# An f32 MoE kernel: the logits banks emptied by ScalarE first, VectorE trees over batches, 512-column combine products, and written-out loops

## The edit

In dispatch, ScalarE copies each logits bank to SBUF as soon as it is complete, tile t+1 ahead of the exponential of tile t, and the copy frees the bank. VectorE works on the copy; its maximum and its sum over batches become trees of three elementwise steps (4, 2 and 1 batches of 128 columns). In combine, the two parts of y lie side by side, so `hi` takes one product of 512 columns in place of two of 256, and VectorE adds the right half to the left (`add_low`). The loops of the first stage, of dispatch and of combine are written out, all but one of GpSimd in combine.

```diff
-        body(0, False)
-        with eng.Fori(1, CHUNKS) as c:
-            body(c, True)
+        for c in range(CHUNKS):
+            body(c, c > 0)
...
+            def tree(step, src, half, out, op):
+                step.done(dve.tensor_tensor(half[:, :, :], src[:, 0:B // 2, :], src[:, B // 2:B, :], op))
+                step.wait()
+                step.done(dve.tensor_tensor(half[:, 0:B // 4, :], half[:, 0:B // 4, :], half[:, B // 4:B // 2, :], op))
+                step.wait()
+                step.done(dve.tensor_tensor(out[:, :], half[:, 0, :], half[:, 1, :], op))
...
-                    dve.wait_ge(ring_ready[slot], ONE + uses + 1)
-                    step.done(dve.tensor_reduce(batch_max[:, :], ring[slot][:, :, :].rearrange("p b n -> p n b"), AX.X, ALU.max))
+                    dve.wait_ge(ring_used[slot], ONE + uses + 1)
+                    mine = kept[t % NKEPT][:, :, :]
+                    tree(step, mine, half_max, batch_max, ALU.max)
...
-                    step.done(dve.tensor_reduce(total[:, :], buf(t).rearrange("p b n -> p n b"), AX.X, ALU.add))
+                    tree(step, buf(t), half_sum, total, ALU.add)
...
                 def keep(c, t):
-                    slot, _ = use(c, "L", t)
-                    act.wait_ge(logits_read, ONE + MT * c + t + 1)
+                    slot, uses = use(c, "L", t)
+                    act.wait_ge(ring_ready[slot], ONE + uses + 1)
...
                 def body(c, before):
+                    keep(c, 0)
                     for t in range(MT):
+                        if t + 1 < MT:
+                            keep(c, t + 1)
                         act.wait_ge(shifted, ONE + MT * c + t + 1)
                         act.activation(probs[t % NPROB][:, :, :], probs[t % NPROB][:, :, :], ACT.Exp).then_inc(exp_ready, 1)
-                        keep(c, t)
                         if before and t == 1:
                             slots_away(c - 1)
...
+                def add_low(b, t):
...
+                    dve.wait_ge(half_ready, ONE + n + 1)
+                    part = h[t // NT][:, t % NT, :]
+                    dve.scalar_tensor_tensor(out=part, in0=o_ps[t % 2][:, E:2 * E], scalar=inverse[:, t % NROW:t % NROW + 1], in1=part,
+                                             op0=ALU.mult, op1=ALU.add).then_inc(h_ready, 1)
...
-                        for p, q in ((hi, y_hi), (hi, y_lo), (lo, y_hi)):
-                            ins = pe.matmul(o_ps[t % 2][:, 0:E], p[s][:, c, :], q[k][:, at, :],
-                                            start=(at == 0 and p is hi and q is y_hi), stop=(at == CHUNKS - 1 and p is lo))
+                        pe.matmul(o_ps[t % 2][:, :], hi[s][:, c, :], y_both[k][:, at, :, :].rearrange("p i e -> p (i e)"),
+                                  start=(at == 0), stop=(at == CHUNKS - 1), skip_group_check=True)
+                        ins = pe.matmul(o_ps[t % 2][:, 0:E], lo[s][:, c, :], y_both[k][:, at, 0, :],
+                                        start=False, stop=(at == CHUNKS - 1), skip_group_check=True)
```

More of the change, by code:

```diff
@@ L147, in rounds @@
 def rounds(eng, body, total, per, extra=0):
[L151 to L155, removed]
+    for u in range(total - per):
+        body(u, u % per, u // per)
     for j in range(per + extra):
@@ L1071, in dispatch_and_experts @@
         y_sb = sb("y_sb", [P, PER, SIDES, E])
-        kept = [sb(f"kept{i}", [P, B, P]) for i in range(2)]
+        NKEPT = 2
+        kept = [sb(f"kept{i}", [P, B, P]) for i in range(NKEPT)]
+        half_max, half_sum = sb("half_max", [P, B // 2, P]), sb("half_sum", [P, B // 2, P])
         ring = [ps(f"ring{i}", [P, B, P]) for i in range(2)]
@@ L1084, in dispatch_and_experts @@
         logits_read = sem("logits_read")
-        logits_stored = sems("logits_stored", 2)
+        logits_stored = sems("logits_stored", NKEPT)
         dve_step = sem("dve_step")
@@ L1134, in store_logits @@
                     sp.wait_ge(ring_used[slot], ONE + n + 1)
-                    sp.dma_start(logits_out[:, t * P:(t + 1) * P, bass.ds(c * P, P)].rearrange("b p n -> p b n"), kept[t % 2][:, :, :]
-                                 ).then_inc(logits_stored[t % 2], 16)
+                    sp.dma_start(logits_out[:, t * P:(t + 1) * P, bass.ds(c * P, P)].rearrange("b p n -> p b n"), kept[t % NKEPT][:, :, :]
+                                 ).then_inc(logits_stored[t % NKEPT], 16)
                 STORE_AT = 5
@@ L1151, in _ @@
                 sp.wait_ge(y_stored, ONE + 16 * STORES * CHUNKS)
-                for i in range(2):
-                    sp.wait_ge(logits_stored[i], ONE + 16 * CHUNKS * MT // 2)
+                for i in range(NKEPT):
+                    sp.wait_ge(logits_stored[i], ONE + 16 * CHUNKS * MT // NKEPT)
             @block.vector
             def _(dve):
-                PER_CHUNK = 3 * MT
+                PER_CHUNK = 7 * MT
                 buf = lambda t: probs[t % NPROB][:, :, :]
+                def tree(step, src, half, out, op):
[4 more added lines that the diff above has]
+                    step.done(dve.tensor_tensor(out[:, :], half[:, 0, :], half[:, 1, :], op))
                 def logits(c, t, step):
+                    n = MT * c + t
                     slot, uses = use(c, "L", t)
-                    dve.wait_ge(ring_ready[slot], ONE + uses + 1)
+                    dve.wait_ge(ring_used[slot], ONE + uses + 1)
+                    mine = kept[t % NKEPT][:, :, :]
                     step.wait()
-                    step.done(dve.tensor_reduce(batch_max[:, :], ring[slot][:, :, :].rearrange("p b n -> p n b"), AX.X, ALU.max))
-                    n = MT * c + t
+                    tree(step, mine, half_max, batch_max, ALU.max)
                     if not (isinstance(c, int) and c == 0 and t < NPROB):
@@ L1170, in logits @@
                     step.wait()
[L1171 to L1175, removed]
+                    dve.tensor_tensor(buf(t), mine, batch_max[:, :].unsqueeze(1).to_broadcast([P, B, P]), ALU.subtract).then_inc(shifted, 1)
+                    dve.wait_ge(logits_read, ONE + n)
+                    step.done(dve.tensor_reduce(step_max[:, :], mine, AX.X, ALU.max))
+                    step.wait()
+                    dve.tensor_tensor(row_max[:, t, :], row_max[:, t, :], step_max[:, :], ALU.max).then_inc(logits_read, 1)
                 def sums(c, t, step):
@@ L1224, in keep @@
                 def keep(c, t):
-                    slot, _ = use(c, "L", t)
-                    act.wait_ge(logits_read, ONE + MT * c + t + 1)
-                    if not (isinstance(c, int) and c == 0 and t < 2):
-                        act.wait_ge(logits_stored[t % 2], ONE + 16 * (c * (MT // 2) + t // 2))
-                    act.activation(kept[t % 2][:, :, :], ring[slot][:, :, :], ACT.Copy).then_inc(ring_used[slot], 1)
+                    slot, uses = use(c, "L", t)
+                    act.wait_ge(ring_ready[slot], ONE + uses + 1)
+                    if not (isinstance(c, int) and c == 0 and t < NKEPT):
+                        act.wait_ge(logits_read, ONE + MT * c + t - NKEPT + 1)
+                        act.wait_ge(logits_stored[t % NKEPT], ONE + 16 * (c * (MT // NKEPT) + t // NKEPT))
+                    act.activation(kept[t % NKEPT][:, :, :], ring[slot][:, :, :], ACT.Copy).then_inc(ring_used[slot], 1)
                 def body(c, before):
+                    keep(c, 0)
                     for t in range(MT):
+                        if t + 1 < MT:
+                            keep(c, t + 1)
                         act.wait_ge(shifted, ONE + MT * c + t + 1)
                         act.activation(probs[t % NPROB][:, :, :], probs[t % NPROB][:, :, :], ACT.Exp).then_inc(exp_ready, 1)
-                        keep(c, t)
                         if before and t == 1:
@@ L1252, in body @@
                                            inverse[t % 2][:, :].unsqueeze(1).to_broadcast([P, B, P]), ALU.mult).then_inc(probs_ready, 1)
-                body(0, False)
-                with pool.Fori(1, CHUNKS) as c:
-                    body(c, True)
+                for c in range(CHUNKS):
+                    body(c, c > 0)
             @block.tensor
@@ L1345, in combine @@
         y_raw = [sb(f"y_raw{i}", [P, GROUP, E]) for i in range(2)]
-        y_hi = [sb(f"y_hi{i}", [P, CHUNKS, E], F32R) for i in range(2)]
-        y_lo = [sb(f"y_lo{i}", [P, CHUNKS, E], F32R) for i in range(2)]
+        y_both = [sb(f"y_both{i}", [P, CHUNKS, 2, E], F32R) for i in range(2)]
         x1_sb = [sb(f"x1{i}", [P, NT, E]) for i in range(HALVES)]
@@ L1363, in combine @@
         x1_ready, o_stored = sems("x1_ready", HALVES), sems("o_stored", HALVES)
-        h_ready = sem("h_ready")
+        half_ready, h_ready = sem("half_ready"), sem("h_ready")
         ve_ready, rstd_ready, hn_ready, out_ready = sem("ve_ready"), sem("rstd_ready"), sem("hn_ready"), sem("out_ready")
@@ L1369, in batches @@
         def batches(eng, body):
[L1371 to L1377, removed]
+            for b in range(B):
```

(21 more changed lines are left out.)

## What the kernel has to compute

```python
logits = jnp.einsum('bmd,dnp->bmnp', x, phi)            # 8 x 1024 x (64 x 32)
dispatch = jax.nn.softmax(logits, axis=0)               # over the batches
combine = jax.nn.softmax(logits.reshape(bsz, m, n * p), axis=-1).reshape(bsz, m, n, p)
slots = jnp.einsum('bmd,bmnp->bnpd', x, dispatch)
y = jnp.einsum('bnpd,nde->bnpe', slots, W) + b[None, :, None, :]
out = jnp.einsum('bnpd,bmnp->bmd', y, combine)
```

## Where the time went without the edit

| what | value |
|---|---|
| median of three runs | 3016.3 us |
| profiled execution: its time, its span | 3018.85 us, 3017.1 us |
| PE, PEld, DVE, ACT, POOL busy over the span | 92%, 69%, 73%, 49%, 25% |
| PE busy, 1500 to 2400 us (dispatch) | 100% in each stretch of 100 us, clock 1.00 |
| DVE busy, same stretches | 83 to 88% |
| GpSimd multiply of a dispatch tile (L1251) | 2358 ns |
| DVE maximum over batches (L1165), sum over batches (L1182) | 1224 ns, 1942 ns |
| DVE elementwise, PSUM or SBUF: 1024 columns (L1171), 256 columns (L1550), 8 columns (L1175) | 1224 ns, 407 ns, 168 ns |
| start to start of two 256-column combine products (2805.20, 2805.32) | 0.12 us |
| start to start of two 512-column attention products that follow each other (L726 at 699.75, L751 at 699.97) | 0.22 us |
| half a combine tile: 8 transposes and 24 products (2800.35 to 2804.09) | 3.74 us |
| idle of the first combine product, all from "issue" | 4.6 us |

### Its profile

One profiled execution on the slowest core, in us unless ns is written; L12 is line 12 of the kernel. 1 busy time (PEld: TensorE's weight loads), 2 busy tenths in 40 slices (PEclk: granted clock), 3 DMA queues, 4 the chain that ended last, 5 costly groups with the idle time before them and its releaser, 6 DMA issues. The chain is left out here.

```text
span 3017.1 us, 55046 instructions
## 1 busy us (share of the span) xinstructions
PE 2786.3 (92%) x21056; PEld 2073.9 (69%) x21056; DVE 2188.4 (73%) x3071; ACT 1477.2 (49%) x2532; POOL 747.9 (25%) x849
## 2 busy tenths in 40 slices
PE   8969999999999999576899999999999976999998
PEld 4633333333333333154899999999999976999998
DVE  7967777777777777076788888888888854555554
ACT  4542767777777777445232222232222314565664
POOL 4540121221212121255232232332223310111011
PEclk9986999999999999888999999999999997999999
DMA  6775464545455452275344444443444435665663
GB/s 212 262 239 81 78 101 73 101 79 98 83 93 87 88 92 52 70 243 181 83 100 97 98 110 125 104 104 97 99 123 112 104 85 215 202 218 182 217 203 111
DMA packets 349664, 384.92 MB, mean 128 GB/s; under 512 B 18868, under 2 KB 299832, under 8 KB 339000
## 3 DMA queue, kind: packets, MB, share of 16 engines
q1 hardware_dynamic: 349496, 382.67, 49.5%
HBM read 221.91 MB, written 159.91 MB: 127 GB/s over the span
## 5 line engine op out<-in xcount | busy, mean ns | idle before, releaser
L653 DVE TENSOR_REDUCE att_mx<-att_row_ps 128x1 f32<-128x1024 f32 (+7 forms) x768 | 710.2, 955 | 239.5 <-PE att_row_ps L729 227.5
L615 ACT ACTIVATE att_probs<-att_col_ps 128x512 f32<-128x512 f32 (+3 forms) x1536 | 674.2, 492 | 319.0 <-PE att_col_ps L751 306.6
L726 PE MATMUL att_row_ps<-att_k,att_q 96*128 96x512 bf16 (+3 forms) x1536 | 454.6, 340 | 54.2 <-DMA att_k<-parts 25.1
L1264 PE MATMUL disp_ring<-moe_phi,moe_xfT 128*128 (+1 forms) x4096 | 483.5, 277 | 9.7 <-ACT disp_kept L1230 7.1
L1251 POOL TENSOR_TENSOR disp_probs<-disp_probs,disp_inverse 128x1024 f32<-128x1024 f32 x128 | 301.7, 2357 | 737.0 <-DVE disp_inverse L1187 737.0
L1277 PE MATMUL disp_slots_ps<-disp_probs,moe_xf 128*128 128x128 f32 x4096 | 478.3, 275 | 2.6 <-POOL disp_probs L1251 2.6
L1264 PEld LDWEIGHTS disp_ring<-moe_phi,moe_xfT 128*128 128x128 f32 x4096 | 472.5, 194 | 10.7 <-ACT disp_kept L1230 7.7
L1277 PEld LDWEIGHTS disp_slots_ps<-disp_probs,moe_xf 128*128 128x128 f32 x4096 | 469.9, 192 | 4.5 <-POOL disp_probs L1251 3.0
L1235 ACT ACTIVATE disp_probs<-disp_probs 128x1024 f32<-128x1024 f32 x128 | 135.4, 1058 | 689.2 <-DVE disp_probs L1171 689.2
L751 PE MATMUL att_col_ps<-att_q,att_k 99*128 99x512 bf16 (+3 forms) x1536 | 450.7, 332 | 18.4 <-ACT att_probs L615 18.3
L751 PEld LDWEIGHTS att_col_ps<-att_q,att_k 99*128 99x128 bf16 x1536 | 141.8, 97 | 332.9 <-issue 223.1
(11 more groups left out here) (115 smaller groups left out, 3612.3 us busy)
## 6 DMA issues: line engine op xcount, KB each, us to landing
logits<-disp_kept SPq DMA_DIRECT2D x128, 512.0 KB, 5.4
comb_rows<-logits SPq DMA_DIRECT2D x64, 1024.0 KB, 4.9
parts<-qkv_parts SPq DMA_DIRECT2D x64, 384.0 KB, 2.8
att_q<-parts SPq DMA_DIRECT2D x192, 128.0 KB, 5.1
att_k<-parts SPq DMA_DIRECT2D x192, 128.0 KB, 7.6
v_ones<-qkv_v_ones SPq DMA_DIRECT2D x16, 1024.0 KB, 5.5
att_v<-v_ones SPq DMA_DIRECT2D x32, 512.0 KB, 10.1
att_T<-att_o_sb SPq DMA_DIRECT2D x32, 512.0 KB, 3.1
```

Of the source, the lines that this page charges most:

```text
L615: ins = act.activation(probs[i][:, h, 0:width], col_ps[slot][:, 0:width], ACT.Exp, scale=float(HD) ** -0.5)
L653: ins = dve.tensor_reduce(dst, src, AX.X, ALU.max)
L726: ins = pe.matmul(dst, q_rows[g][0:SCORE_ROWS, h, qt * P:(qt + 1) * P], k_rows[g][0:SCORE_ROWS, h, k0:k0 + width], start=True, stop=True)
L1264: ins = pe.matmul(ring[slot][:, b, :], xfT[:, e, b * S + t * P:b * S + (t + 1) * P], phi_sb[:, e, bass.ds(c * P, P)], start=(e == 0), stop ...
```

## Timing with the edit

Slower: a run takes 11.9% more time than it did.

The changed kernel takes 3375.93 us (median of 4 runs, 3374.84 to 3377.1) against 3016.79 us: 1.1188 times the time before, 95% interval 1.117 to 1.1206. It is 359 us slower. The profiled execution has a span of 3373.1 us, 356.0 us longer than that of before.

What follows compares the result with a forecast made beforehand. The prediction took TensorE to bound dispatch and combine, with ScalarE's new order making it wait. Its sum was 3016 + 194 + 8 - 12 - 4 = 3202 us, given as 3200, 8 in 10 between 3150 and 3240 us.

Steps and rivals of the forecast that it cites:

- the first cause: In dispatch, ScalarE's exponential of tile t stands behind the copy of tile t+1; TensorE idles 12.9 us per chunk, +194 us.
- work that hides: VectorE's trees in dispatch were said to shorten work already hidden behind TensorE, which is never idle; no gain counted.
- three waits per chunk: TensorE idles in dispatch before slots_away's experts, the other experts and tile 5's logits: 4.3, 6.1, 2.5 us, times 15.
- the first wait: Experts after tile 2's logits wait for slots_away, now behind tile 2's copy and exponential on ScalarE: 4.3 us per chunk.
- the third wait: Logits of tile 5 wait for the second add_bias, behind the logits of tile 4: 2.5 us per chunk.
- the chain of a tile: In dispatch's other tiles, copy, exponential, tree, reciprocal and GpSimd take 7.3 us against TensorE's 7.14: +8 us.
- the 512-column products: In combine, 0.12 us per 256 columns against 0.22 for 512 saves some 0.01 us on each of 1024 products: -12 us.
- the written-out loops: Loops written out were to give back a few us of instruction issue: -4 us.
- The rival: Bank freed some 3 us earlier lets TensorE run ahead without waits: 3000 us; given little, faster by over 0.3% 0.07.

## Afterwards

### Why the prediction was right in its direction and too low in its size

The prediction said 3200 us, 3150 to 3240; measured were 3375.93. The direction and the first cause hold, and the forecast misses 176 us, in two terms: the products behind a wait were priced at full clock, and VectorE's maximum tree was taken for work that hides.

**The main cause of the slowdown is ScalarE's new order, and it was foreseen.** The copy of tile t+1 was put ahead of the exponential of tile t, so the exponential waits for logits that TensorE makes later. With this order put back, and VectorE reading the PSUM bank again with one reduction for the maximum, the changed kernel took 3006.47 us; with VectorE's part alone put back it took 3304.25. So the order by itself costs 298 us: 205 of idle TensorE, and 92 of slower products behind the waits. The prediction gave three waits per chunk of 4.3, 6.1 and 2.5 us, +194 us over the kernel. With VectorE on time, in the run of 3304.25 us, they measure 3.9, 5.9 and 2.1 us. In the changed kernel TensorE's idle time before the experts and before the logits grew by 201 us in all ((179.7 + 34.6) - (9.7 + 3.6)), and some 30 us of that belong to VectorE: the first wait is 5.9 us long there and not 3.9, as VectorE is late too. This term was right to within a tenth.

**Missing term: products behind a wait were priced at full clock.** The prediction counted idle time only. Behind a wait of 4 to 6 us the granted clock is 0.50, the lower of the two levels (1.2 GHz), for the first products, and the 16 products of an expert group take 5.1 to 6.7 us in place of 3.62. Behind the third wait, of 2.1 us, the 32 products of the logits took some 5.4 us in at least 10 of 15 chunks, in place of 3.74. Dispatch grew by 378 us, TensorE's idle time in it by 263 us (the waits above, 62 us for the probabilities, and 0 at its end); the other 115 us are time in which TensorE was busy but slower. Over 1500 to 2400 us it did 5541 products in 726 busy us, 7.6 per us, against 8.5 before. That part wasn't taken away by itself; with ScalarE's order and VectorE's part both put back, where the clock is 1.00 again over these 900 us, it is gone but for 5 us. This is the largest error, about two thirds of the miss. The kernel before shows the price once, at the start of dispatch: behind a wait of 4.75 us the logits that start at 1457.47 take 6.26 us in place of 3.74, at a clock of 0.50 in their first 3 us.

TensorE: Matmul & The Clock Gate, part 1, of the Trainium skill says that the array has two clocks, 1.2 and 2.4 GHz, and that idleness puts it on the lower one. The trace agrees: 0.50 in the stretch behind a wait of 5.95 us, and 1.00 in the kernel before from 1500 to 2400 us, where TensorE was never idle.

**Mis-sized term: the chain of a tile.** The prediction took VectorE's maximum tree, three elementwise steps in place of one reduction, for work that hides, gave it no price, and took the tile for 7.3 us, +8 us in all. Where no experts lie between, the tile is 8.45 us: groups of logits start at 2104.24, 2112.70 and 2121.15 us. The tree's second step is to take 0.42 us and takes 2.44, because it has two SBUF inputs and starts while GpSimd's multiply runs; it ends when the multiply ends. In the kernel before, VectorE read the PSUM bank at that moment, and its subtraction took 1.23 us beside the multiply as without it. With the multiply cut to half, the held step became 1.08 us shorter and so did the multiply. VectorE's work on a tile is then 0.63 + 2.44 + 0.29 + 1.23 + 1.21 + 0.17 + 0.69 + 0.43 + 0.29 + 0.95 = 8.33 us, more than TensorE's 7.14, and VectorE becomes the pace. TensorE's idle time before the slots grew by 62 us, not 8 (25 of it is there with VectorE on the bank too), and the late VectorE also prolongs the wait for slots_away. With ScalarE's order alone put back the kernel took 3145.82 us, so VectorE's part by itself costs 139 us; beside ScalarE's order it adds 72 us (3375.93 against 3304.25 with VectorE on the bank). With only the maximum tree taken out, one reduction over the same SBUF copy in its place, the kernel took 3301.12 us (one run), so it is the tree, and not the copy, that costs.

SBUF — State Buffer, "Who interferes with whom", of the Trainium skill states this: "A DVE instruction with two SBUF inputs contends with a GpSimd instruction that reads SBUF", the later one blocks until the first is done, and a reduction never contends. The runs agree: the two-input step ended 0.28 us after the multiply, and the reduction over the same copy ran beside a multiply in 1.82 us, within the 1.81 to 1.95 us of all 128 of them.

**Right, but small.** Combine was to gain 12 us by the 512-column products and gained 18. Their steady pace gives 11 (3.65 in place of 3.74 us per half tile), though the figures that the prediction names, two times 0.12 us against 0.22, would give 20. TensorE's busy time in combine fell by 14 us, and its idle time by 4: the one wait of 4.6 us put down to "issue", ahead of a product in the middle of combine (2765.50), is gone with the written-out loops, which were to give 4. The stages ahead of dispatch are 4 us shorter, but that gain isn't shown: with the same first stages dispatch began anywhere from 1430.3 to 1433.9 us in the other runs, and at 1433.4 before. add_low (482 ns, 64 times) fits in VectorE's idle time, as TensorE is never idle from 2900 to 3300 us. The rival, that the earlier freed bank lets TensorE run ahead, is refuted: the order of its products is fixed, and it waits 201 us more than before ahead of the logits and the experts.

The sum as measured: +201 (waits at experts and logits), +62 (waits for the probabilities), +115 (lower clock), -18 (combine), -4 (stages ahead) = +356 us of span.

### What to carry to other kernels

Before an independent piece is moved ahead of another on the same engine, ask what the moved piece waits for, as the other then waits for it too: here a copy of 1.0 us on ScalarE brought a wait for 7 us of products with it, and 298 us in all. When work moves from PSUM to an SBUF copy, look at what GpSimd does at that moment: here a VectorE step with two SBUF inputs was held for the rest of GpSimd's multiply, and a reduction with one, or a step with its second input in PSUM, was not. And a wait of several us on TensorE costs more than its length: here the slower products behind the waits added 115 us to 263 us of idle time.

### What the runs showed of the hardware that was not expected

- GpSimd's multiply is lengthened too. Where the first tree step is still running when the multiply starts, the multiply takes 2.66 us; where no step with two SBUF inputs is running at its start, 2.35 us.
- A reduction over batches of 1024 columns takes 1.16 to 1.23 us from PSUM and 1.81 to 1.96 us from SBUF; PSUM is not the slower source here.
- The length of the wait alone does not set the loss behind it. With ScalarE's order in place and VectorE on the bank, the 16 products behind a wait of 3.93 us took 5.38 to 6.45 us in place of 3.62, and those behind one of 5.90 us took 5.13 to 6.65 us.
